# One written-out order per engine for two attentions, the shared MLP and the first experts, with three PSUM banks in turn

**Profiler page.** One profiled execution on the slowest core, in us unless ns is written; L12 is line 12 of the kernel. 1 busy time (PEld: TensorE's weight loads), 2 busy tenths in 40 slices (PEclk: granted clock), 3 DMA queues, 4 the chain that ended last, 5 costly groups with the idle time before them and its releaser, 6 DMA issues.

```text
span 1222.8 us, 23443 instructions
## 1 busy us (share of the span) xinstructions
PE 1095.0 (90%) x7264; PEld 893.1 (73%) x7264; DVE 501.8 (41%) x2640; ACT 509.9 (42%) x1880; POOL 323.5 (26%) x319
## 2 busy tenths in 40 slices
PE   5999988698999999879989735999999999999996
PEld 4777776455666666457767525999999999999995
DVE  3688886422232322247898641222222222222221
ACT  1987789211111111069999702322332233322331
POOL 4144333200423334110423222222222222222222
PEclk8998899798999999989999857999999999999998
DMA  9823000004656563390100026999999999999990
GB/s 329 319 106 114 20 19 33 20 28 137 137 129 153 122 160 43 82 386 22 46 13 16 12 75 226 319 322 305 316 317 320 311 304 317 313 323 307 314 318 9
DMA packets 151788, 218.92 MB, mean 179 GB/s; under 512 B 15214, under 2 KB 124229, under 8 KB 151200
## 3 DMA queue, kind: packets, MB, share of 16 engines
q1 hardware_dynamic: 132768, 203.40, 48.8%
q0 software_dynamic: 18944, 14.62, 7.2%
HBM read 184.74 MB, written 43.09 MB: 186 GB/s over the span
## 4 chain that ended last, share of the span: by engine, by line
PE 61%; DVE 14%; issue 8%; DMA 7%; POOL 5%; ACT 3%; SPq 1%; POOLq 0%; DVEq 0%; ACTq 0%
PE bank L1066 19%; PE bank L1079 18%; PE bank L1006 6%; POOL rows L648 4%; PE bank L963 4%; PE bank L1017 3%; DVE probs L1402 3%; DMA rows<-ffn_in,scatter_i 2%; ACT probs L1142 2%; PE bank L973 2%; DMA early<-rows 2%; PE bank L759 2%; DMA stream<-arena,slot_token 2%; PE bank L1052 1%; PE bank L846 1%
## 5 line engine op out<-in xcount | busy, mean ns | idle before, releaser
L1315 ACT ACTIVATE dhidT<-bank,b1T 128x128 f32<-128x128 f32 x512 | 146.3, 369 | 308.2 <-PE bank L1066 308.2
L1066 PE MATMUL bank<-probsT,arena 128*128 128x128 f32 x2048 | 240.9, 276 | 0.0
L1066 PEld LDWEIGHTS bank<-probsT,arena 128*128 128x128 f32 x2048 | 235.4, 193 | 0.5 <-DVE probsT L1737 0.4
L1079 PE MATMUL bank<-arena,dhidT 128*128 128x256 f32 x1024 | 231.4, 379 | 0.0
L1079 PEld LDWEIGHTS bank<-arena,dhidT 128*128 128x128 f32 x1024 | 189.8, 190 | 23.2
L1142 ACT ACTIVATE probs<-probs,neg_max 128x128 f32<-128x128 f32 x512 | 197.8, 392 | 6.9 <-DVE neg_max L1402 6.8
L712 POOL DMA_INDIRECT out<-probsT,slot_token x64 | 98.6, 1540 | 375.7 <-DMA out<-probsT,slot_token 326.5
L1754 DVE TENSOR_TENSOR probsT<-bank,b_wide 128x256 f32<-128x256 f32 x64 | 27.2, 424 | 346.4 <-PE bank L1079 346.4
L648 POOL DMA_INDIRECT rows<-ffn_in,scatter_i x80 | 79.9, 998 | 209.6 <-DVE scatter_i L1544 180.3
L683 POOL DMA_INDIRECT stream<-arena,slot_token x48 | 72.5, 1511 | 174.3 <-DVE arena L1708 162.3
L1402 DVE CUSTOM_DVE_ANT_0 probs<-bank,mask 128x128 f32<-128x128 f32 x512 | 112.6, 283 | 13.9 <-PE bank L780 13.3
(11 more groups left out here) (154 smaller groups left out, 1310.4 us busy)
## 6 DMA issues: line engine op xcount, KB each, us to landing
arena<-L_ffn_w SPq DMA_DIRECT2D x128, 1024.0 KB, 7.3
rows<-zeros SPq DMA_DIRECT2D x13, 1024.0 KB, 9.8
drows<-rows SPq DMA_DIRECT2D x64, 132.0 KB, 7.5
arena<-L_ffn_w_gate SPq DMA_DIRECT2D x16, 352.0 KB, 3.9
arena<-L_ffn_w_up SPq DMA_DIRECT2D x16, 352.0 KB, 4.5
early<-rows SPq DMA_DIRECT2D x16, 264.0 KB, 2.7
early<-x SPq DMA_DIRECT2D x8, 512.0 KB, 5.8
arena<-L_ffn_w_down SPq DMA_DIRECT2D x16, 256.0 KB, 3.2
```

Source lines behind the costliest of these rows:

```text
L1066: mm = pe.matmul(bank[2 + 2 * (u % 2) + half][:, jj * P:(jj + 1) * P], w1_sb[u][:, c, j * P:(j + 1) * P], drowsT[:, u % 2, c, :], start=c ...
L1079: last_ = pe.matmul(bank[6 + u % 2][:, 0:D], dhidT[:, u % 2, j, :], w2_sb[u][:, j, :], start=j == 0, stop=j == J1 - 1)
L1315: last_ = act.activation(dhidT[:, u % 2, j, :], bank[2 + 2 * (u % 2) + half][:, jj * P:(jj + 1) * P], ACT.Gelu, bias=b1T[:, j, bass.ds(e, 1)])
```

**Starting point.**

| | us |
|---|---|
| time before, median of 3 | 1226.96 (1225.93 to 1229.83) |
| profiled execution: its own time / span | 1224.77 / 1222.8 |
| mean granted TensorE clock | 0.946 |
| TensorE busy, whole span | 1095.0 (90%) |
| VectorE / ScalarE / GpSimd busy | 501.8 / 509.9 / 323.5 |

**Task.**

```python
h = _L0_tok_ref(x, ...)                            # strided convolution, mean of 2 rows, layer norm
h = h + _L0_attn_ref(_layernorm(h), ...)           # 16 heads of 16, window of 64 tokens
h = h + _L0_ffn_ref(_layernorm(h), ...)            # 16 experts, top 2, capacity 320, plus a shared MLP
h = h + _L1_attn_ref(_layernorm(h), ...)           # 16 heads, causal
h = h + _L1_ffn_ref(_layernorm(h), ...)            # 64 experts, top 3, capacity 128
...
# _L0_ffn_ref, with _mlp = silu(h @ wg) * (h @ wu) @ wd
expert_inputs = zeros((E, C, d)).at[idx_flat, pos_c].add(x_pair)
expert_outputs = vmap(_mlp)(expert_inputs, w_gate, w_up, w_down)
return x + _mlp(x, sw_gate, sw_up, sw_down) + output_tokens
```

**Patch.** The repeated bodies `pair_0` and `pair_1` and the loops of the first experts are gone. Every engine has one written-out order of pieces from the first convolution to the last routing, in which pieces of neighbouring stages are mixed. The shared MLP is cut into 8 pairs of 256 tokens, with gate and up side by side in one bank; it, the turned rows of the experts and the experts' results are now jobs too, on the same three banks, and one `JOB_ORDER` numbers all jobs. The gates of the experts use the four score banks. Row buffers of the experts go from 2 to 3 (`erows`), their turned rows from 1 to 2 (`rowsT`), their result buffers from 2 to 4 (`yrows`), the input and indices of the scatter from 1 to 2 (`ffn_in`, `scatter_i`); each expert keeps its own gates and tokens. `h` comes back in 8 loads, one per pair, and the second layer's weights are loaded behind the last piece of the shared MLP.

```diff
-        GROUPS = N // BANK
-        GROUPS_BEFORE = GROUPS // 2
+        SHARED_EARLY = 4
...
-        ffn_in = sb("ffn_in", [P, 2, ROW])
+        ffn_in = sb("ffn_in", [P, 2, 2, ROW])
...
-        yrows = [part(NCT * D).rearrange("p (s d) -> p s d", s=NCT) for _ in range(2)]
+        yrows = [part(NCT * D).rearrange("p (s d) -> p s d", s=NCT) for _ in range(4)]
+        shT = [part(NFT * 2 * P).rearrange("p (j n) -> p j n", j=NFT) for _ in range(2)]
+        sh_act = [part(2 * P) for _ in range(NFT)]
...
-            rowsT = ctx_b.enter_context(nc.sbuf_tensor("rowsT", [P, DC, C0], F32))
+            rowsT = ctx_b.enter_context(nc.sbuf_tensor("rowsT", [P, 2, DC, C0], F32))
...
-        erows = early[:, 0:2 * NCT * ROW].rearrange("p (u s d) -> p u s d", u=2, s=NCT)
+        erows = early[:, 0:3 * NCT * ROW].rearrange("p (u s d) -> p u s d", u=3, s=NCT)
...
+        JOB_ORDER = (
+            (0, 0, CONV1), (0, 0, CONV0), (0, 1, CONV1), (0, 1, CONV0), (0, 0, TURN), (0, 0, K), (0, 0, Q), (0, 0, V), (0, 2, CONV0),
...
+        job_place = {job: (n % len(job_bank), n // len(job_bank)) for n, job in enumerate(JOB_ORDER)}
+        for L in (L0, L1, SHARED, EXPERTS):
+            L.jobs = {(i, k): place for (n, i, k), place in job_place.items() if n == L.n}
...
-            sp.dma_start(h[:, 0:2, :], stream_rows[:, 0:2, :]).then_inc(h_loaded, 16)
-            sp.dma_start(h[:, 2:B, :], stream_rows[:, 2:B, :]).then_inc(h_loaded_rest, 16)
-            sp.wait_ge(sh_y, 2 * GROUPS)
+            for p in range(PAIRS):
+                sp.dma_start(h[:, 2 * p:2 * p + 2, :], stream_rows[:, 2 * p:2 * p + 2, :]).then_inc(h_loaded[p], 16)
+            wait_written(sp, SHARED, (PAIRS - 1, SHARED_DOWN))
...
+            def shared_gate_up(p, j):
+
+                f, m = FT[j]
+                pe.wait_ge(L0.input_kept, p + 1)
+                bk, full = new_job(SHARED, p, GATE_UP + j)
+                for n, w in enumerate((sw_gate, sw_up)):
+                    for c in range(DC):
+                        last = pe.matmul(bk[0:m, n * D:(n + 1) * D], w[:, c, f:f + m], all_inT[:, c, 2 * P * p:2 * P * (p + 1)],
+                                         start=c == 0, stop=c == DC - 1)
+                last.then_inc(full, 1)
...
+            turn_ffn_in(L0, 5); values(L0, 6, 1); shared_gate_up(0, 1); route(L0, 5); project_out(L0, 6); turn_probs(L0, 7, 0, 0)
+            turn_probs(L0, 7, 0, 1); turn_probs(L0, 7, 0, 2); turn_probs(L0, 7, 0, 3); shared_gate_up(0, 2); values(L0, 7, 0)
...
+            shared_gate_up(5, 1); shared_gate_up(5, 2); shared_gate_up(6, 0); shared_down(4); shared_down(5); turn_normed(L1, 0)
+            shared_gate_up(6, 1); project_qk(L1, 0, 1); project_qk(L1, 0, 0); project_v(L1, 0); scores(L1, 0, 0); turn_normed(L1, 1)
...
             def expert_input(L, i):
 
-                wait(dve, L.scattered, 16 * 2 * L.K * i)
+                wait(dve, L.scattered[i % 2], 16 * 2 * L.K * (i // 2))
                 if L is L0:
 
-                    wait(dve, L.input_added, i)
-                ln_apply(L, 1, i, h_tile(i), lambda t: ffn_in[:, t, 0:D], L.ffn_ready)
+                    wait(dve, L.input_added, i - 1)
+                ln_apply(L, 1, i, h_tile(i), lambda t: ffn_in[:, i % 2, t, 0:D], L.ffn_ready)
...
             def result_b(e, s):
 
+                wait(dve, e_added, 16 * NCT * (e - 3))
+                dve.wait_ge(e_slots, e + 1)
+                wait_written(dve, EXPERTS, (e, DOWN + s))
```

More of the change, by code:

```diff
@@ L106, in __init__ @@
         self.mix_done = sem(f"mix_done_{n}")
-        self.scattered = sem(f"scattered_{n}")
+        self.scattered = [sem(f"scattered_{n}{b}") for b in range(2)]
         self.normed_ready = sem(f"normed_ready_{n}")
@@ L131, in __init__ @@
         self.rstd_ready = [sem(f"rstd_ready_{n}{w}") for w in norms]
-        self.job_full = [sem(f"job_full_{n}{b}") for b in range(3)]
-        self.job_free = [sem(f"job_free_{n}{b}") for b in range(3)]
+class Jobs:
+    def __init__(self, n):
+        self.n = n
 def build(nc, a, out):
@@ L356, in job_places @@
[L356 to L367, removed]
+        job_full = [sem(f"job_full{b}") for b in range(len(job_bank))]
+        job_free = [sem(f"job_free{b}") for b in range(len(job_bank))]
@@ L453, in load_down, with load_gate_up @@
[L453 to L457, removed]
+            def load_gate_up(e):
+                u = e % 2
+                wait(sp, e_gu, NFT * (e - 1))
+                s = ew_in[u]
+                sp.dma_start(gate_w[u], a["L0_ffn_w_gate"][bass.ds(e, 1)].rearrange("a (c p) f -> p (a c) f", c=DC)).then_inc(s, 16)
+                sp.dma_start(up_w[u], a["L0_ffn_w_up"][bass.ds(e, 1)].rearrange("a (c p) f -> p (a c) f", c=DC)).then_inc(s, 16)
@@ L462, in load_down, with load_rows @@
                              a["L0_ffn_w_down"][bass.ds(e, 1), full * P:F0].rearrange("a p d -> p a d")).then_inc(s, 16)
             full = sum(m == P for _, m in CT)
[L466 to L473, removed]
+            def load_rows(e):
+                u = e % 3
+                wait_written(sp, EXPERTS, (e - 3, ROWS), (e - 3, ROWS + 1))
+                wait(sp, e_slots, e - 2)
+                sp.dma_start(erows[:, u, 0:full, :], rows0[bass.ds(e * C0, full * P)].rearrange("(s p) d -> p s d", p=P)).then_inc(er_in[u], 16)
+                sp.dma_start(erows[0:C0 - full * P, u, full, :], rows0[bass.ds(e * C0 + full * P, C0 - full * P)]).then_inc(er_in[u], 16)
@@ L495, in _ @@
                 fill_zeros(rows1, fill1, FILLS[1] * (i - 4) // (PAIRS - 4), FILLS[1] * (i - 3) // (PAIRS - 4))
[L498 to L508, removed]
+            for b in range(2):
+                sp.wait_ge(L0.scattered[b], 16 * K0 * PAIRS)
+            for e in range(3):
+                load_rows(e)
             stream_rows = stream[0:N].rearrange("(b p) d -> p b d", p=P)
-            sp.wait_ge(sh_add, 2 * GROUPS_BEFORE)
+            sp.wait_ge(L0.input_added, PAIRS)
+            wait_read(sp, SHARED, *((p, SHARED_DOWN) for p in range(SHARED_EARLY)))
             sp.dma_start(stream_rows, h[:, :, :]).then_inc(h_stored, 16)
[L514 to L519, removed]
+            for e in range(NE0):
+                if e + 3 < NE0:
+                    load_rows(e + 3)
+                if e + 2 < NE0:
+                    load_gate_up(e + 2)
+                    load_down(e + 2)
             sp.wait_ge(e_added, 16 * NCT * NE0)
-            sp.dma_start(h[:, 0:2, :], stream_rows[:, 0:2, :]).then_inc(h_loaded, 16)
-            sp.dma_start(h[:, 2:B, :], stream_rows[:, 2:B, :]).then_inc(h_loaded_rest, 16)
-            sp.wait_ge(sh_y, 2 * GROUPS)
+            for p in range(PAIRS):
+                sp.dma_start(h[:, 2 * p:2 * p + 2, :], stream_rows[:, 2 * p:2 * p + 2, :]).then_inc(h_loaded[p], 16)
+            wait_written(sp, SHARED, (PAIRS - 1, SHARED_DOWN))
             def load_w1(e, u, first):
@@ L559, in _ @@
             sp.dma_start(out.rearrange("b p d -> p b d"), h[:, :, :]).then_inc(h_final, 16)
-            sp.wait_ge(L1.scattered, 16 * 2 * K1 * PAIRS)
+            for b in range(2):
+                sp.wait_ge(L1.scattered[b], 16 * K1 * PAIRS)
             for u in range(RING1):
@@ L628, in scale_tokens @@
             def scale_tokens(i):
[L630 removed]
+                pool.wait_ge(L0.tok_normed, i + 1)
                 if i == 0:
@@ L672, in _ @@
-            for i in BODIES:
-                pair_0(i)
-            def add_b(i, first, last):
-                for u in range(2):
-                    e = 2 * i + u
-                    wait(pool, e_added, 16 * NCT * e)
-                    wait(pool, e_yfree, NCT * (e + 1))
-                    settle(pool, i)
-                    for s, (r, m) in enumerate(CT):
-                        g.indirect_dma_start(stream, bass.IndirectOffsetOnAxis(ap=slot_token[0:m, u, s:s + 1], axis=0),
-                                             yrows[u][0:m, s, :], None, bounds_check=N + NCT * P - 1,
-                                             compute_op=ALU.add).then_inc(e_added, 16)
@@ new lines, in add_b @@
+            def add_b(e):
+                if e == 0:
+                    pool.wait_ge(h_stored, 16)
+                    pool.wait_ge(fill_stream, 16)
+                wait(pool, e_added, 16 * NCT * e)
+                wait_read(pool, EXPERTS, *((e, DOWN + s) for s in range(NCT)))
+                for s, (r, m) in enumerate(CT):
+                    g.indirect_dma_start(stream, bass.IndirectOffsetOnAxis(ap=slot_token[0:m, e, s:s + 1], axis=0),
+                                         yrows[e % 4][0:m, s, :], None, bounds_check=N + NCT * P - 1,
+                                         compute_op=ALU.add).then_inc(e_added, 16)
@@ L728, in new_job @@
                     if b_ != b:
-                        pe.wait_ge(L.job_free[b_], n_)
+                        pe.wait_ge(job_free[b_], n_)
                     n = max(n, n_) if b_ == b else n
-                wait(pe, L.job_free[b], n)
-                return job_bank[b], L.job_full[b]
```

(137 more changed lines are left out.)

922 lines of the change are left out of this document (473 added, 449 removed).

**Forecast.** The prediction left the second-layer experts at some 476 us and saw no engine full in the first 747 us, where everything is decided. Gains of 10 + 15 + 4 + 15 + 11 = 55 us gave about 1171 us, range 1146 to 1196.

**Outcome.** Change in run time: -6.2%.

The kernel after takes 1149.41 us (median of 4 runs, 1148.8 to 1153.35), the kernel before 1226.45 us (median of 4, 1223.52 to 1229.83). The ratio is 0.9378, with a 95% interval of 0.9345 to 0.941: 77 us less. The profiled execution took 1149.92 us, with a span of 1148.2.

The account below looks back on a forecast made before the run.

Parts of the forecast that it names:

- both attentions, by better order: Both attention stages: no engine is full, so reordering gains half a microsecond to one per pair, about 10 us.
- first seam, attention to experts: Between 220 and 240 us: shared MLP pieces placed inside the first attention's tail take about 15 us off.
- first experts: First-layer experts: TensorE idles 7 us; three banks, longer row buffers and four result buffers return 4.
- second seam, experts to attention: Late shared MLP before the second attention: softmax starts some 15 us earlier, remaining pieces filling TensorE's holes.
- end of the second attention: Pair 7's input waits until pair 6 is scattered; two input buffers remove that wait, 11 us.
- The way to the other side: Fixed orders delay jobs for another engine's late result: 3 us on each of 16 pairs, about 1240 us; slower: 0.05.

**Why the prediction was right in direction and short in size.**

The forecast was 1171 us, a gain of 55; measured were 1149.4, a gain of 77. That is inside the stated range of 1146 to 1196, near its lower end. The main cause of the outcome is the denser order inside the two attentions, about 27 of 74 us up to the second experts: with the shared MLP taken out of the tail of the first attention again, that attention still reached its last routing product 16.5 us earlier than before, and with the shared MLP taken out of the second attention the exponentials of the eight pairs took 152.0 instead of 162.6 us. Both of these runs keep the second buffer for the scatter's input, and no run has the new order without it. In the old order that buffer alone left the attentions as long as they were, 205.4 and 161.9 us against 206.6 and 162.6; what the new order would be worth without it is open. The seams gave about 28 together but are three different things, and the experts' buffers 11. Term by term, in us:

| step of the prediction | forecast | measured |
|---|---|---|
| both attentions, by better order (with two input buffers) | 10 | 16.5 + 10.6 = 27.1 |
| first seam, attention to experts | 15 | 7.4 overlap + 5.9 shared MLP without pauses = 13.3 |
| first experts | 4 | 11.1 |
| second seam, experts to attention | 15 | 22.8 earlier - 8.0 given back = 14.8 |
| end of the second attention | 11 | 7.7 |
| sum | 55 | 74.0 |

- *"A better order can give back little there."* This is the step that was most mis-sized, 10 against 27 us. It was read from busy shares of 50 us, 45.3 for TensorE, as if the rest were all that could be won. But TensorE's busy time held work at the lower clock. Summed over windows of 4 us, busy time times one minus the granted clock, 13.2 us were lost between 32 and 240 us before, and 5.0 between 32 and 232 after (6.4 between 32 and 224 with the shared MLP taken out of the tail). The other idle time could be won too. ScalarE was busy only 161.3 of 206.6 us from the first exponential to the last routing product; in the denser order it is busy 159.6 of 189.0, and VectorE 160.4, so no engine is full there even now. In the second attention ScalarE is what sets the limit: with the shared MLP taken out it is busy 148.4 of 152.0 us between the exponentials, against 150.3 of 162.6 before. How much of the 16.5 us is the clock's, and how much the waits', was not separated: in the places looked at, around 92 and 144 us, the clock fell just after TensorE had waited.
- *The experts.* TensorE's idle time in one window, 1.9 of 50 us, was taken as 7 us for the stage, of which 4 return. The stage had 11.8 us of pauses. With the experts' buffers alone (four for the results, own gates and tokens for each expert) 8.3 of them went, and the stage took 182.9 us from the first gate product to the last instead of 194.0. The mechanism was foreseen; its size was read from one window and then cut by a guess.
- *The first seam.* The 15 us of overlap were 13.3 in all, but only 7.4 are overlap: with the shared MLP's early half moved behind the attention again, the experts began 7.4 us later and the kernel took 8 us more. The other 5.9 are mostly pauses of TensorE between the last routing product and the experts' first, 5.2 us in the kernel before and none when the shared MLP is cut into pairs. That two different things add up to nearly 15 is luck.
- *The second seam.* The softmax was to start about 15 us earlier. The first projection came 18.5 us earlier, counted from the experts' end, and the first exponential 22.8 us earlier, counted from the experts' last gates. What the prediction did not have is the price: six table loads of ScalarE, 7.7 us, in a stretch where ScalarE is full, so that the 14.8 us that were left come near the forecast by luck. Closing the seam, with all of the shared MLP ahead of the second attention, cost 11.5 us at the first exponential, but 3.5 at the last and 6 us on the kernel. The Trainium skill, page "ScalarE: Activation LUTs", section "Rules for kernel authors", asks to group functions by their table set and to do all of one set before switching; the trace agrees. The same page of the Trainium skill, section "What ACT_TABLE_LOAD costs", gives some 2.66 us for every switch with the drain; here a load takes 1.28 us, it starts 0.02 us behind a Silu and the exponential starts 0.02 us behind it, 1.3 us in all, and the measurement decides.
- *The end of the second attention.* The wait of pair 7's input for a scatter was to vanish with two buffers (11 us). In the kernel before the buffers alone took 3.5 us off the end (51.7 to 48.2 us). This step took the input to be ready when the projection before it was done, by about 710 us. The projection ran from 710.12 to 713.55, and the deviation that the input also needs was computed by GpSimd only after the scatters of pair 6 had been issued, up to 718.8, while the input was written from 722.58 on. So only some 3.8 us of the 11 hung on the buffer. In the kernel after, the end is 7.7 us shorter, but VectorE still waits, now for the scatter of pair 5: its indices were ready only at 634.3 us, its last rows were issued at 641.8 and had landed at 648.2, and the input of pair 7 started at 648.3. A deeper ring helps only as far as the scatter two pairs back has been issued in time.
- *The way to the other side,* fixed orders that hold a job back for a late result of another engine, did not come in the kernel after. (Its sum was off too: 1227 plus 48, less half of the 45 us of the other terms, is about 1252, not 1240.) It did come where one engine's order alone was changed in the kernel before: computing the deviations ahead of the scatter cost 42 us, because VectorE waited up to 8.7 us for a scatter, and the same order with a second buffer still cost 10 us. That is the mechanism with its price, and it suggests that the engines' orders have to be changed together.

**What to carry to other kernels.**

Look for the engine that a stage is full of when it is at its best, and ask why it isn't full now; the idle share of the busiest engine understates the gain when part of its busy time is at a lower clock. First cut the chains that run through buffers (four result buffers for two and an own place for each expert's small results gave 11 us), then overlap stages; and before work is moved into a stage, price it on the engine that is full there, table loads included. An order is a property of all engines at once: moving one engine's pieces alone passes the wait on.

**What the runs showed of the hardware.**

- VectorE's pair of `tensor_scalar` instructions of 128x256 float32, SBUF to SBUF, took 2.2 to 2.6 us while GpSimd ran two `tensor_tensor` of 1.27 us each, five times in the kernel before, and 0.73 us otherwise. The Trainium skill, page "GPSIMD Engine Reference", section "Key points", says that GpSimd shares its SBUF interfaces with VectorE, with contention for instructions in a 2-port mode or with two SBUF inputs; the trace agrees that the two engines hold each other up, and does not show which of the two conditions held.
- TensorE's granted clock fell from 1.00 (2.4 GHz) to 0.50 (1.2 GHz) at about 92 us in the kernel before, 1.5 us after a pause of 1.76 us, though the engine had begun to work again, and stayed there for 6 us. It had been busy 1.96 us between 88 and 92. In the kernel after it kept 1.00 from 36 to 176 us.
- A scatter of 128 rows was issued by GpSimd in 0.97 us with 0.3 us between two, and the last of a pair mostly landed 2.2 to 2.4 us after its issue began (1.8 to 4.0 in all); while the 2 MB of `h` were being written out it took 5.8 us before and 6.3 after.
